# Last eight states of a selective scan summed on TensorE, in a changed order of the tail

## Chip, cores and metric

One Trainium2 chip, all 8 cores, one launch. Each core computes one half (256 tokens) of one of four sequences; no core waits for another. The metric is device time in microseconds (us) of the slowest core.

## What is computed

```python
def _ssm_forward(hidden_states, z, ...):          # a selective scan: 512 channels, 16 states
    u = silu(xc + conv_b[None, :, None])
    delta = softplus(einsum('er,brl->bel', dt_proj_w, dt_lo) + dt_proj_b[None, :, None])
    A = -exp(A_log)
    def step(state, xs):
        d_t, B_t, C_t, u_t = xs
        state = state * exp(d_t[..., None] * A) + (d_t * u_t)[..., None] * B_t[:, None, :]
        y_t = einsum('ben,bn->be', state, C_t)     # the sum over 16 states
        return (state, y_t)
    y = y + D[None, :, None] * u
    y = y * silu(z)
    return swapaxes(y, 1, 2)

x = x + _ssm_forward(ctx_1024, _layernorm(x), ...)
x = x + einsum('bsi,oi->bso', _layernorm(x), ternary_quantize(weight)) + bias
```

## The kernel before

The order of work on every engine is written out by hand, with semaphores between the engines; an engine takes its instructions in that order. Everything is float32.

The 512 channels are four tiles (`et` 0 to 3) of 128 partitions. A tile has 16 states, taken in 8 pairs (`PN` = 2) or 4 groups (`GN` = 4); over all tiles there are 64 states (`k`), 32 pairs and 16 groups. A core has 256 own tokens (`OWN`) and 256 tokens ahead of them. For every state the tokens ahead are folded into one starting value:

- TensorE makes the early drive of a pair (`make_early_drive`, L613, matmuls at L627) in one of two halves of `early_drive`; ScalarE makes the early decay (L457);
- VectorE multiplies and adds them up (`sum_early`, L797, L805), one state at a time. `early_drive` has room for two pairs, so the early drive of a pair waits for VectorE's early sums of the pair two before it.

Then, for the own tokens:

- GpSimd makes the drive of a group (L327), ScalarE the decay (L471), VectorE adds the starting values (L813) and runs the recurrence over a pair (`scan`, L826);
- a group's states are weighted with C on GpSimd (`weight`, L331, L340), except groups 3, 7, 11 and 15, which VectorE weights pair by pair (L839);
- TensorE sums the weighted states over a tile into the bank `y_sum` by matmuls with the identity (`sum_states`, L637, L647), behind a skip term (`add_skip`, L631, L635) that opens the tile's sum and waits for the y of the tile before it, as that frees the bank;
- VectorE multiplies the sum with the gate (`take_y`, L862, L873); the residual is added on GpSimd for tiles 0 and 1 (L348), on VectorE for tiles 2 and 3 (L860).

TensorE's loop over the pairs (L704 to L725) issues in step `pair` the early drive of `pair` and then the sum of `pair - 8` (`SUM_LAG`); steps 32 to 35 have only sums. In the steps of `FEED_AT` it also issues a `feed` (L666), a matmul of the second layer that needs the finished x1 of one tile.

VectorE's loop (L919 to L950) runs over the states; the third y (tile 2) and its residual stand in it behind the early sum of state 62 (`DVE_SLOT`, slot 14 of the last tile).

The last two groups, 14 and 15 (eight states, pairs 28 to 31), are not summed by TensorE: `PE_PAIRS` ends its loop at pair 27, and VectorE adds them in `add_late` (L843 to L854: 1024, 512 and 256 wide) and joins them to `y_sum` at L871.

```python
for t in range(TT):
    for e in range(ET - 1):
        turn_x1(t, e)
feed(0, ET - 2)
for e in range(ET - 1):
    feed(1, e)
```

These lines (L729 to L734) follow TensorE's loop: x1 of the first three tiles is transposed into two banks for the statistics of the second layer norm. VectorE takes the statistics (six at L960 for the first three tiles, two at L963 for the last one, which TensorE transposes once its residual is there, L675), then mean and variance (L966), the reciprocal root (L888 to L894, with ScalarE's L479 and L481), and scales the second layer's product (L977, one operation for each 128 tokens; each waits for the last feed of its bank, L670). Two transfers write the output.

Of the kernel before, what the change touches and what calls it, by code (L numbers as in the profile page):

```python
# [22 lines left out]
ALU = mybir.AluOpType  # L23
# [5 lines left out]
OWN = L // HALVES  # L29
BEFORE = L - OWN  # L30
# [16 lines left out]
SUM_LAG = 8  # L47
WEIGHT_LAG = 3
DVE_GROUPS = (3, 7, 11, 15)
LATE_GROUPS = 2  # L50
LATE_SLOTS = [group % WEIGHTED_RING for group in range(GROUPS - LATE_GROUPS, GROUPS)]
LATE_ADDS = LATE_GROUPS - 1 + GN.bit_length()
PE_PAIRS = PAIRS - LATE_GROUPS * PG
RESIDUAL_AT = (9, 13)
ROWS_ORDER = (("b", 0), ("b", 1), ("c", 0), ("b", 2), ("b", 3), ("c", 1), ("c", 2), ("c", 3))
RSTD_AT = 3
# [11 lines left out]


ACT_SLOT = {"exponent": 6, "logarithm": 7, "own_delta": 11, "copy_duT": 14}  # L70
DVE_SLOT = {"log_max": 7, "delta": 8, "du": 9, "reach": 9, "take_y": 14}

ACT_FIRST = {"own_delta": 1, "seed": 2, "ternary": {3: 1, 7: 2, 11: 3}}
SIGMOID_AT = (19, 21, 23, 26)
# [1 line left out]
PE_FIRST = {"ternary": {1: (1, (2, 3)), 2: (2, (0, 1)), 3: (2, (2, 3)), 5: (3, (0, 1, 2, 3))}}  # L76
TAP_ORDER = ((0, 1), (0, 2), (0, 3), (1, 1), (1, 2), (1, 3), (2, 1), (2, 2), (3, 1), (2, 3), (3, 2), (3, 3))
PE_SLOT = {"project_dt": 2, "turn_du": 7}
FEED_AT = (29, 33)


def by_dve(pair):

    return sum(q // PG in DVE_GROUPS for q in range(pair))


def by_pool(group):

    return sum(g not in DVE_GROUPS for g in range(group))


def build(nc, w_and_ctx_h, small_h, w_dt_h, w_ffn, rows, xT, b_ff, out):
    with ExitStack() as ctx:  # L93
# [6 lines left out]
        def sem(name):  # L100
            return ctx.enter_context(nc.semaphore(name))
# [145 lines left out]
        s_centred = sem("s_centred")  # L247
        s_sigma = sem("s_sigma")
        s_gate = sem("s_gate")
        s_late = sem("s_late")  # L250
        s_y = sem("s_y")
        s_x1T = sem("s_x1T")
        s_x1T_late = sem("s_x1T_late")
# [56 lines left out]
        def _(pool):  # L310
# [20 lines left out]
            def weight(group):  # L331

                et, g = group // NG, group % NG
                if group in DVE_GROUPS:
                    return
                pool.wait_ge(s_scan, PG * (group + 1))
                if et == 0:
                    pool.wait_ge(ld_c[g], 16)
                slot = weighted[:, group % WEIGHTED_RING]
                pool.tensor_tensor(slot, slot, c_rows[:, g * GN:(g + 1) * GN, :],  # L340
                                   ALU.mult).then_inc(s_pool_weighted, 1)

            def add_residual(et):

# [234 lines left out]
        def _(pe):  # L579
# [57 lines left out]
            def sum_states(pair):  # L637
                et, p = pair // NP, pair % NP
                group = pair // PG
                if p == 0:  # L640
                    add_skip(et)
                if group in DVE_GROUPS:
                    pe.wait_ge(s_dve_weighted, by_dve(pair + 1))
                else:
                    pe.wait_ge(s_pool_weighted, by_pool(group + 1))
                for i in range(PN):
                    last = pe.matmul(y_sum[:, 0:OWN], ident, weighted[:, group % WEIGHTED_RING, pair % PG * PN + i, :],  # L647
                                     start=False, stop=((p == NP - 1 or pair == PE_PAIRS - 1) and i == PN - 1))
                last.then_inc(s_summed, 1)

            def turn_ternary(k, blocks):
# [14 lines left out]
            def feed(t, e):  # L666
                pe.matmul(fed_banks[t], x1T[:, e, t * P:(t + 1) * P], ternary[:, e, :], start=(e == 0), stop=False)  # L667

            def feed_last(t):
                pe.matmul(fed_banks[t], x1T[:, ET - 1, t * P:(t + 1) * P], ternary[:, ET - 1, :], start=False,  # L670
                          stop=True).then_inc(s_fed, 1)
# [29 lines left out]
            turn_ternary(1, (0, 1))  # L701
            turn_du(0)

            for pair in range(PE_PAIRS + SUM_LAG):  # L704
                et, p = pair // NP, pair % NP
                if pair < PAIRS:
                    make_early_drive(pair)
                if et + 1 < ET:
                    if p == PE_SLOT["project_dt"]:
                        project_dt(et + 1)  # L710
                    if p == PE_SLOT["turn_du"]:
                        turn_du(et + 1)
                if et == 0 and p in PE_FIRST["ternary"]:
                    turn_ternary(*PE_FIRST["ternary"][p])
                for e, at in enumerate(FEED_AT):
                    if pair == at:
                        if e == 0:
                            pe.wait_ge(s_duT, ET)
                        pe.wait_ge(s_x1T, e + 1)
                        feed(0, e)  # L720
                if pair == SUM_LAG:
                    pe.wait_ge(s_ternary_copied, ET)
                    pe.wait_ge(s_diag_d, ET)
                if pair >= SUM_LAG:
                    sum_states(pair - SUM_LAG)  # L725

            pe.wait_ge(s_x1T_late, 1)
            pe.wait_ge(s_started, GROUPS)
            for t in range(TT):  # L729
                for e in range(ET - 1):  # L730
                    turn_x1(t, e)
            feed(0, ET - 2)
            for e in range(ET - 1):
                feed(1, e)  # L734
            pe.wait_ge(s_x1T_late, 2)
            for t in range(TT):
                turn_x1(t, ET - 1)
            for t in range(TT):
                feed_last(t)

        @block.vector
        def _(dve):
# [97 lines left out]
                                  decay[:, pair % DECAY_RING, :].rearrange("p (n t) -> p n t", n=PN),  # L840
                                  c_rows[:, PN * p:PN * (p + 1), :], ALU.mult).then_inc(s_dve_weighted, 1)

            def add_late():  # L843

                first, second = [weighted[:, slot] for slot in LATE_SLOTS]
                dve.wait_ge(s_pool_weighted, by_pool(GROUPS))
                dve.wait_ge(s_dve_weighted, by_dve(PAIRS))
                dve.tensor_tensor(first, first, second, ALU.add).then_inc(s_late, 1)  # L848
                states = GN
                while states > 1:  # L850
                    states //= 2
                    dve.wait_ge(s_late, (GN // states).bit_length() - 1)
                    dve.tensor_tensor(first[:, 0:states, :], first[:, 0:states, :], first[:, states:2 * states, :],  # L853
                                      ALU.add).then_inc(s_late, 1)  # L854

            def add_residual(et):

                dve.wait_ge(s_y, et + 1)
# [1 line left out]
                dve.tensor_tensor(x1T[:, et, :], x1T[:, et, :], y[:, et, :], ALU.add).then_inc(s_x1T_late, 1)  # L860

            def take_y(et):  # L862
                if et == ET - 1:
                    add_late()
                dve.wait_ge(s_summed, min(NP * (et + 1), PE_PAIRS))
                dve.wait_ge(s_gate, et // 2 + 1)
                source = y_sum[:, 0:OWN]
                if et == ET - 1:
                    source = y[:, et, :]
                    dve.wait_ge(s_late, LATE_ADDS - 1)  # L870
                    dve.tensor_tensor(source, y_sum[:, 0:OWN], weighted[:, LATE_SLOTS[0], 0, :], ALU.add).then_inc(s_late, 1)  # L871
                    dve.wait_ge(s_late, LATE_ADDS)
                dve.tensor_tensor(y[:, et, :], source, gate[:, et, BEFORE:], ALU.mult).then_inc(s_y, 1)  # L873

            def gate_moments(tiles):

# [41 lines left out]

            for k in range(STEPS + SCAN_LAG + 1):  # L919
                et, n, _, _ = place(k)  # L920
                if k < STEPS:
                    sum_early(k)
                if k >= SCAN_LAG and k - SCAN_LAG < STEPS:
                    lagged = k - SCAN_LAG
                    if lagged % GN == 0:
                        start_group(lagged // GN)
                    if lagged % PN == PN - 1:
                        scan(lagged // PN)
                if k > SCAN_LAG and (k - SCAN_LAG) % PN == 0:
                    pair = (k - SCAN_LAG) // PN - 1  # L930
                    if pair // PG in DVE_GROUPS:
                        weight(pair)
                if et + 1 < ET:
                    if n == DVE_SLOT["log_max"]:
                        log_max(et + 1)
                    if n == DVE_SLOT["delta"]:
                        round_off(et + 1)
                        make_delta(et + 1)
                    if n == DVE_SLOT["du"]:
                        make_du(et + 1)  # L940
                    if n == DVE_SLOT["reach"]:
                        make_reach(et + 1)
                if et == 0 and n == DVE_FIRST["diagonal"]:
                    dve.wait_ge(s_b_copied, 1)
                    dve.wait_ge(s_mask, 1)
                    diagonal(NG - 1)
                if et > 0 and et <= ET - 1 and n == DVE_SLOT["take_y"]:
                    take_y(et - 1)
                    if et == ET - 1:
                        add_residual(et - 1)  # L950

            take_y(ET - 1)
            add_residual(ET - 1)

            for t in range(TT):
                dve.wait_ge(s_x1_turned, TT)
                if t > 0:
                    dve.wait_ge(s_x1_early, TT - t)
                for e in range(ET - 1):
                    dve.bn_stats(x1_stats[:, t, e, :], x1_banks[t][:, e * P:(e + 1) * P]).then_inc(s_stats[1], 1)  # L960
            for t in range(TT):
                dve.wait_ge(s_x1, TT)
                dve.bn_stats(x1_stats[:, t, ET - 1, :], y_sum[:, t * P:(t + 1) * P]).then_inc(s_stats[1], 1)  # L963
# [57 lines left out]
```

## Time and profile before

| what | value |
|---|---|
| median of 3 runs (lowest, highest) | 125.3 us (124.61, 125.32) |
| the profiled execution's own time | 125.31 us |
| its span, slowest core (core 3) | 123.5 us (all cores: 121.3 to 123.5) |
| granted TensorE clock, mean of core 3 | 0.949 |
| busy: TensorE matmul, VectorE, ScalarE, GpSimd | 82%, 85%, 69%, 67% of the span |

All rows below are of core 3. Times count from the first instruction of that core; the execution's own time is 1.81 us longer than the span. TensorE's matmuls are pipelined: the rows overlap, and the distance from start to start is what one costs in a stream. A float32 matmul shows as two records, so a pair of states is four. PE is TensorE, PEld its weight load, DVE VectorE, ACT ScalarE, POOL GpSimd.

### The profile page before, as it was taken

How to read it: one execution, taken by the hardware profiler on the slowest of the kernel's cores; microseconds unless marked ns; L12 is line 12 of the kernel's file. 1: busy time of each engine (PE TensorE's matmuls, PEld its weight loads, DVE VectorE, ACT ScalarE, POOL GpSimd, SP SyncE). 2: the span in 40 equal slices, each digit the busy share in tenths (PEclk: the TensorE clock that was granted, in tenths of full speed). 3: DMA queues.
4: the chain of work that ended last, by engine and by line, in shares of the span. 5: the costliest groups of instructions: out<-in, count | busy, mean ns of one | idle time of the engine just before them, and what ended most of it. 6: DMA issues, size and time to landing. Idle time of an engine off the chain costs nothing. (4 is left out here: it accounts for less than half of the span.)

```text
span 123.5 us, 1551 instructions; the slowest of 8 cores (121.3 to 123.5 us)
## 1 busy us (share of the span) xinstructions
PE 101.8 (82%) x420; PEld 71.1 (58%) x420; DVE 104.5 (85%) x270; ACT 85.4 (69%) x197; POOL 82.5 (67%) x54
## 2 busy tenths in 40 slices
PE   6869999895999645999966999956999899699540
PEld 6324463484787434777854586834688577585110
DVE  2015794999969999669999999999999999999991
ACT  4020699995999679999997999943999895201020
POOL 0053000098594899999999999997999995375030
PEclk9985999999999995599999999999999999999996
DMA  3938880067999995000000000000000000000004
GB/s 103 173 142 184 197 291 8 11 73 107 293 159 324 352 179 135 1 0 5 0 0 0 0 3 0 0 3 0 0 3 5 0 0 3 0 0 0 0 0 170
DMA packets 3947, 9.03 MB, mean 73 GB/s; under 512 B 305, under 2 KB 1233, under 8 KB 3938
## 3 DMA queue, kind: packets, MB, share of 16 engines
q1 hardware_dynamic: 3938, 8.93, 29.1%
q8 instruction: 3, 0.05, 0.1%
q14 instruction: 6, 0.05, 0.1%
HBM read 8.37 MB, written 0.56 MB: 72 GB/s over the span
## 5 line engine op out<-in xcount | busy, mean ns | idle before, releaser
L627 PE MATMUL early_drive<-diag_b,duT 128*128 128x256 f32 x128 | 35.2, 402 | 9.5 <-DVE early_decay L805 7.4
L327 POOL TENSOR_TENSOR drive<-du,b_rows 128x1024 f32<-128x1024 f32 x16 | 38.0, 2385 | 4.5 <-DMA b_rows<-bc_scratch 3.7
L627 PEld LDWEIGHTS early_drive<-diag_b,duT 128*128 128x128 f32 x128 | 24.1, 198 | 16.6 <-DVE early_decay L805 9.3
L457 ACT ACTIVATE early_decay<-reach,a_pos 128x256 f32<-128x256 f32 x64 | 31.6, 496 | 0.0
L471 ACT ACTIVATE decay<-own_delta,a_pos 128x256 f32<-128x256 f32 x64 | 29.5, 462 | 2.2 <-DVE weighted L826 1.7
L340 POOL TENSOR_TENSOR weighted<-weighted,c_rows 128x1024 f32<-128x1024 f32 x12 | 28.3, 2356 | 3.9 <-DVE weighted L826 3.8
L647 PE MATMUL y_sum<-weighted,small 128*128 128x256 f32 x112 | 29.5, 390 | 0.0
L826 DVE TENSOR_TENSOR_SCAN weighted<-decay,drive 128x512 f32<-128x512 f32 x24 | 29.2, 1217 | 0.0
L805 DVE SCALAR_TENSOR_TENSOR early_decay<-early_decay,early_drive 128x256 f32<-128x256 f32 x64 | 25.6, 412 | 2.4 <-PE early_drive L627 2.1
L647 PEld LDWEIGHTS y_sum<-weighted,small 128*128 128x128 f32 x112 | 21.5, 195 | 5.3 <-issue 1.7
L749 DVE SCALAR_TENSOR_TENSOR conv<-decay,small,conv 128x511 f32<-128x511 f32 (+2 forms) x9 | 6.6, 747 | 8.9 <-ACT conv L409 8.7
L826 DVE TENSOR_TENSOR_SCAN decay<-decay,drive 128x512 f32<-128x512 f32 x8 | 9.8, 1226 | 0.1
L591 PE MATMUL decay<-w_and_ctx 128*128 128x512 f32 x12 | 8.2, 824 | 1.6 <-DMA w_and_ctx<-in_w_and_ctx 1.6
L380 POOL TENSOR_SCALAR neg_mean_w<-row_sum 128x4 f32<-128x4 f32 x1 | 0.2, 223 | 13.8 <-DVE abs_w L908 13.8
L409 ACT ACTIVATE conv<-decay,small 128x512 f32<-128x512 f32 x3 | 2.3, 780 | 9.8 <-PE decay L591 9.8
L805 DVE DVE_READ_ACCUMULATOR early_decay<-early_decay,early_drive 128x1 f32 x64 | 9.0, 140 | 0.0
L400 POOL TENSOR_TENSOR x1b<-x1b,ff_bias 128x384 f32<-128x384 f32 x2 | 2.7, 1349 | 5.8 <-ACT x1b L575 5.8
L591 PEld LDWEIGHTS decay<-w_and_ctx 128*128 128x128 f32 x12 | 2.8, 257 | 6.4 <-DMA w_and_ctx<-in_w_and_ctx 3.8
L442 ACT ACTIVATE own_delta<-proj 128x255 f32<-128x255 f32 x4 | 1.5, 384 | 7.0 <-DVE reach L794 6.3
L313 POOL TENSOR_TENSOR diag_b<-masked_ident,b_turned 128x1024 f32<-128x1024 f32 x3 | 5.6, 1897 | 0.4 <-ACT b_turned L533 0.4
L839 DVE TENSOR_TENSOR weighted<-decay,c_rows 128x512 f32<-128x512 f32 x8 | 5.6, 698 | 0.1
L376 POOL TENSOR_SCALAR masked_ident<-small 128x128 f32<-128x128 f32 x1 | 0.6, 611 | 7.1 <-DMA small<-in_small 7.1
(114 smaller groups left out, 150.2 us busy)
## 6 DMA issues: line engine op xcount, KB each, us to landing
b_rows<-bc_scratch SPq DMA_DIRECT2D x4, 512.0 KB, 10.6
c_rows<-bc_scratch SPq DMA_DIRECT2D x4, 512.0 KB, 14.5
w_ff<-in_w_ffn SPq DMA_DIRECT2D x1, 1024.0 KB, 7.4
gate<-in_rows SPq DMA_DIRECT2D x1, 1024.0 KB, 10.5
w_and_ctx<-in_w_and_ctx SPq DMA_DIRECT2D x2, 320.0 KB, 4.5
x1T<-in_xT SPq DMA_DIRECT2D x1, 512.0 KB, 18.7
out<-x1b SPq DMA_DIRECT2D x2, 256.0 KB, 2.1
w_and_ctx<-in_w_and_ctx SPq DMA_DIRECT2D x1, 384.0 KB, 6.3
```

What stands on the lines that cost most here:

```text
L313: pool.tensor_tensor(diag_b[:, g], masked_ident[:].unsqueeze(1).unsqueeze(1).broadcast_to([P, CH, GN, P]), b_turned[:, :, g * GN:(g + 1) * ...
L327: pool.tensor_tensor(drive[:, group % DRIVE_RING], du[:, et % 2, BEFORE:].unsqueeze(1).broadcast_to([P, GN, OWN]), b_rows[:, g * GN:(g + 1 ...
L340: pool.tensor_tensor(slot, slot, c_rows[:, g * GN:(g + 1) * GN, :], ALU.mult).then_inc(s_pool_weighted, 1)
L457: act.activation(early_decay[:, k % EARLY_RING, :], reach[:, et % 2, :], ACT.Exp, scale=a_pos[:, et, n:n + 1]).then_inc(s_early_decay, 1)
L471: last = act.activation(decay[:, pair % DECAY_RING, half:half + OWN], own_delta[:, et % 2, :], ACT.Exp, scale=a_pos[:, et, n:n + 1])
L591: last = pe.matmul(in_banks[e], w_in[e][:, k, :], cT[:, k, :], start=(k == 0), stop=(k == KM - 1))
L627: last = pe.matmul(early_drive[:, pair % 2, c * PN * P:(c + 1) * PN * P], duT[:, et % 2, c, :], diag_b[:, g, c, j:j + PN, :].rearrange("p ...
L647: last = pe.matmul(y_sum[:, 0:OWN], ident, weighted[:, group % WEIGHTED_RING, pair % PG * PN + i, :], start=False, stop=((p == NP - 1 or p ...
L749: dve.scalar_tensor_tensor(conv[:, e, k:], in_banks[e][:, 0:L - k], taps[:, e, DC - 1 - k:DC - k], conv[:, e, k:], ALU.mult, ALU.add).then ...
L805: dve.scalar_tensor_tensor(faded, faded, 1.0, driven, ALU.mult, ALU.mult, accum_out=start[:, k:k + 1]).then_inc(s_start, 1)
L826: dve.tensor_tensor_scan(state, decay[:, pair % DECAY_RING, :], drive[:, group % DRIVE_RING, j:j + PN, :].rearrange("p n t -> p (n t)"), 0 ...
L839: dve.tensor_tensor(weighted[:, group % WEIGHTED_RING, j:j + PN, :], decay[:, pair % DECAY_RING, :].rearrange("p (n t) -> p n t", n=PN), c ...
```

## The change

TensorE now sums all 32 pairs. `add_late` and the join at L871 are gone; the gate reads `y_sum` directly for the last tile too. TensorE's sums keep the lag of 8 up to step 27; from step 28 on a table gives them, two pairs in some steps and none in step 30. The feeds move: the first from step 29 to 27, the second from 33 to 31, the third into step 33. The third y moves on VectorE from slot 14 to slot 12 of the last tile. Behind TensorE's loop the sums of pairs 28 to 31 follow the transposes, with the feeds of the second bank around them. VectorE takes the six statistics of the first three tiles ahead of the last y. GpSimd's weighting of group 14 is issued in two halves, one for each pair, with a wait and a signal for each.

```diff
-LATE_GROUPS = 2
...
-PE_PAIRS = PAIRS - LATE_GROUPS * PG
+SPLIT_GROUP = GROUPS - 2
+SUMS_AT = {28: (20, 21), 29: (22, 23), 30: (), 31: (24,), 32: (25,), 33: (26, 27)}
+FEED_LATE_AT = 33
...
-DVE_SLOT = {"log_max": 7, "delta": 8, "du": 9, "reach": 9, "take_y": 14}
+DVE_SLOT = {"log_max": 7, "delta": 8, "du": 9, "reach": 9, "take_y": 14, "last_take_y": 12}
...
-FEED_AT = (29, 33)
+FEED_AT = (27, 31)
...
-                pool.wait_ge(s_scan, PG * (group + 1))
...
+                for first, last in ((0, PN), (PN, GN)) if group == SPLIT_GROUP else ((0, GN),):
+                    pool.wait_ge(s_scan, PG * group + last // PN)
+                    slot = weighted[:, group % WEIGHTED_RING, first:last, :]
+                    pool.tensor_tensor(slot, slot, c_rows[:, g * GN + first:g * GN + last, :],
+                                       ALU.mult).then_inc(s_pool_weighted, 1)
...
-                if pair >= SUM_LAG:
-                    sum_states(pair - SUM_LAG)
-
-            pe.wait_ge(s_x1T_late, 1)
+                if pair == FEED_LATE_AT:
+                    pe.wait_ge(s_x1T_late, 1)
+                    feed(0, ET - 2)
+                for summed in SUMS_AT.get(pair, (pair - SUM_LAG,) if pair >= SUM_LAG else ()):
+                    sum_states(summed)
+
             pe.wait_ge(s_started, GROUPS)
             for t in range(TT):
                 for e in range(ET - 1):
                     turn_x1(t, e)
-            feed(0, ET - 2)
-            for e in range(ET - 1):
-                feed(1, e)
+            feed(1, 0)
+            for pair in range(SUMS_AT[max(SUMS_AT)][-1] + 1, PAIRS):
+                sum_states(pair)
+            feed(1, 1)
             pe.wait_ge(s_x1T_late, 2)
             for t in range(TT):
                 turn_x1(t, ET - 1)
-            for t in range(TT):
-                feed_last(t)
+            feed_last(0)
+            feed(1, 2)
+            feed_last(1)
...
             def take_y(et):
-                if et == ET - 1:
-                    add_late()
-                dve.wait_ge(s_summed, min(NP * (et + 1), PE_PAIRS))
+                dve.wait_ge(s_summed, NP * (et + 1))
...
-            take_y(ET - 1)
-            add_residual(ET - 1)
...
                 for e in range(ET - 1):
                     dve.bn_stats(x1_stats[:, t, e, :], x1_banks[t][:, e * P:(e + 1) * P]).then_inc(s_stats[1], 1)
+            take_y(ET - 1)
+            add_residual(ET - 1)
```

TensorE's order from the early drive of pair 29 to the last sum of the loop, before (L627 early drive, L647 sums, L667 feed, L635 skip term):

```order
L627 MATMUL early_drive<-diag_b,duT 128x256 x2
L667 MATMUL proj<-ternary,x1T 128x512
L647 MATMUL y_sum<-weighted,small 128x256 x2
L627 MATMUL early_drive<-diag_b,duT 128x256 x2
L647 MATMUL y_sum<-weighted,small 128x256 x2
L627 MATMUL early_drive<-diag_b,duT 128x256 x2
L647 MATMUL y_sum<-weighted,small 128x256 x2
L635 MATMUL y_sum<-u,diag_d 128x256
L647 MATMUL y_sum<-weighted,small 128x256 x2
L667 MATMUL proj<-ternary,x1T 128x512
L647 MATMUL y_sum<-weighted,small 128x256 x6
```

In the piece above each early drive is followed by one pair of sums. The same engine and place in the changed program, from the sums of step 28 on (L626 early drive, L634 skip term):

```order
L647 MATMUL y_sum<-weighted,small 128x256 x4
L626 MATMUL early_drive<-diag_b,duT 128x256 x2
L647 MATMUL y_sum<-weighted,small 128x256 x4
L626 MATMUL early_drive<-diag_b,duT 128x256 x4
L667 MATMUL proj<-ternary,x1T 128x512
L634 MATMUL y_sum<-u,diag_d 128x256
L647 MATMUL y_sum<-weighted,small 128x256 x4
L667 MATMUL proj<-ternary,x1T 128x512
L647 MATMUL y_sum<-weighted,small 128x256 x4
```

Sums 20 to 23 moved ahead of the last two early drives, in pairs, and the skip term now has a feed ahead of it.

TensorE's end before, from the transposes of the first three tiles (L675 to `early_drive` and `start`) to the last feeds (L670):

```order
L675 MATMUL early_drive<-small,x1T 128x128 x3
L675 MATMUL start<-small,x1T 128x128 x3
L667 MATMUL proj<-ternary,x1T 128x512
L667 MATMUL early_drive<-ternary,x1T 128x512 x3
L675 MATMUL y_sum<-small,x1T 128x128 x2
L670 MATMUL proj<-ternary,x1T 128x512
L670 MATMUL early_drive<-ternary,x1T 128x512
```

And in the changed program, from the same transposes on:

```order
L675 MATMUL early_drive<-small,x1T 128x128 x3
L675 MATMUL start<-small,x1T 128x128 x3
L667 MATMUL early_drive<-ternary,x1T 128x512
L647 MATMUL y_sum<-weighted,small 128x256 x8
L667 MATMUL early_drive<-ternary,x1T 128x512
L675 MATMUL y_sum<-small,x1T 128x128 x2
L670 MATMUL proj<-ternary,x1T 128x512
L667 MATMUL early_drive<-ternary,x1T 128x512
L670 MATMUL early_drive<-ternary,x1T 128x512
```

Eight matmuls (pairs 28 to 31) stand between the transposes, with one feed ahead of them and one behind, and one feed stands between the last feeds of the two banks.

VectorE's end before, from the last scan (L826) to the late statistics (L963):

```order
L826 SCALAR_TENSOR_TENSOR decay<-decay,drive 128x512
L839 TENSOR_TENSOR weighted<-decay,c_rows 128x512
L848 TENSOR_TENSOR weighted<-weighted 128x1024
L853 TENSOR_TENSOR weighted<-weighted 128x512
L853 TENSOR_TENSOR weighted<-weighted 128x256
L871 TENSOR_TENSOR y<-y_sum,weighted 128x256
L873 TENSOR_TENSOR y<-y,gate 128x256
L860 TENSOR_TENSOR x1T<-x1T,y 128x256
L960 BN_STATS x_stats<-early_drive 128x6 x3
L960 BN_STATS x_stats<-start 128x6 x3
L963 BN_STATS x_stats<-y_sum 128x6 x2
```

And in the changed program (L830 scan, L843 weighting, L940 and L946 statistics, L856 gate, L851 residual):

```order
L830 SCALAR_TENSOR_TENSOR decay<-decay,drive 128x512
L843 TENSOR_TENSOR weighted<-decay,c_rows 128x512
L940 BN_STATS x_stats<-early_drive 128x6 x3
L940 BN_STATS x_stats<-start 128x6 x3
L856 TENSOR_TENSOR y<-y_sum,gate 128x256
L851 TENSOR_TENSOR x1T<-x1T,y 128x256
L946 BN_STATS x_stats<-y_sum 128x6 x2
```

Four adds are gone, and the six statistics stand ahead of the gate.

## Rows read from the trace of the kernel before

**Rows 1.** Chain of waits, its end: start us, us, engine and line.

```profile
111.17 0.70 DVE weighted L839
...
111.97 1.24 DVE weighted L848
...
113.23 1.38 DVE weighted L853
...
115.19 0.44 DVE y L871
...
115.65 0.44 DVE y L873
...
116.45 1.28 DVE x_stats L960 x6
```

**Rows 2.** Timeline of VectorE: start us, us, line, operation, out<-in, count.

```profile
103.31 0.39 DVE L805 SCALAR_TENSOR_TENSOR early_decay<-early_decay,early_drive 128x256 f32<-128x256 f32 x1
...
103.63 0.20 DVE L813 TENSOR_TENSOR drive<-start,drive 128x4 f32<-128x4 f32 x1
...
105.50 0.45 DVE L873 TENSOR_TENSOR y<-y_sum,gate 128x256 f32<-128x256 f32 x1
...
116.11 0.42 DVE L860 TENSOR_TENSOR x1T<-x1T,y 128x256 f32<-128x256 f32 x1
...
117.64 0.48 DVE L963 BATCH_NORM_STATS2 x_stats<-y_sum 128x6 f32<-128x128 f32 x2
...
120.28 0.74 DVE L977 SCALAR_TENSOR_TENSOR x1b<-early_drive,rstd,x1b 128x512 f32<-128x512 f32 x1
```

**Rows 3.** Timeline of TensorE from 94 us; in brackets idle before, and its releaser.

```profile
94.51 1.03 PE L627 MATMUL early_drive<-diag_b,duT 128*128 128x256 f32 x4
...
96.83 1.13 PE L627 MATMUL early_drive<-diag_b,duT 128*128 128x256 f32 x4 [0.43 <-DVE early_decay L805]
...
106.00 0.70 PE L635 MATMUL y_sum<-u,diag_d 128*128 128x256 f32 x2 [1.04 <-DVE y L873]
106.54 1.03 PE L647 MATMUL y_sum<-weighted,small 128*128 128x256 f32 x4
107.40 1.02 PE L667 MATMUL proj<-ternary,x1T 128*128 128x512 f32 x2
108.26 2.75 PE L647 MATMUL y_sum<-weighted,small 128*128 128x256 f32 x12
110.85 0.49 PE L675 MATMUL early_drive<-small,x1T 128*128 128x128 f32 x3
...
111.51 1.02 PE L667 MATMUL proj<-ternary,x1T 128*128 128x512 f32 x2
...
116.58 0.44 PE L675 MATMUL y_sum<-small,x1T 128*128 128x128 f32 x2 [1.48 <-DVE x1T L860]
116.86 1.02 PE L670 MATMUL proj<-ternary,x1T 128*128 128x512 f32 x2
```

**Rows 4.** Timeline of GpSimd, its last weighting.

```profile
107.96 2.35 POOL L340 TENSOR_TENSOR weighted<-weighted,c_rows 128x1024 f32<-128x1024 f32 x1 [2.14 <-DVE weighted L826]
```

**Rows 5.** Windows: length, busy PE, PEld, DVE, ACT, POOL, granted clock, DMA.

```profile
50.00:51.00 1.00, 1.00 (x4) 0.82 (x3) 1.00 (x6) 1.00 (x3) 1.00 (x2) 0.50 0.00 0
...
102.50:104.90 2.40, 2.40 (x12) 1.83 (x10) 2.40 (x7) 1.24 (x3) 1.43 (x1) 1.00 0.01 3
104.90:106.00 1.10, 0.07 (x1) 0.00 (x0) 1.06 (x5) 0.71 (x2) 0.93 (x1) 1.00 0.00 0
...
114.60:116.60 2.00, 0.52 (x3) 0.02 (x1) 1.77 (x5) 0.00 (x0) 0.00 (x0) 1.00 0.00 0
```

**Rows 6.** Timeline of TensorE around 50 us.

```profile
47.57 2.08 PE L627 MATMUL early_drive<-diag_b,duT 128*128 128x256 f32 x4 [1.45 <-ACT duT L448]
...
50.29 1.91 PE L647 MATMUL y_sum<-weighted,small 128*128 128x256 f32 x4
52.00 1.51 PE L627 MATMUL early_drive<-diag_b,duT 128*128 128x256 f32 x4
```

More of the change, by code:

```diff
@@ L49 @@
 DVE_GROUPS = (3, 7, 11, 15)
-LATE_GROUPS = 2
-LATE_SLOTS = [group % WEIGHTED_RING for group in range(GROUPS - LATE_GROUPS, GROUPS)]
-LATE_ADDS = LATE_GROUPS - 1 + GN.bit_length()
-PE_PAIRS = PAIRS - LATE_GROUPS * PG
+SPLIT_GROUP = GROUPS - 2
+SUMS_AT = {28: (20, 21), 29: (22, 23), 30: (), 31: (24,), 32: (25,), 33: (26, 27)}
+FEED_LATE_AT = 33
 RESIDUAL_AT = (9, 13)
@@ L249, in build @@
         s_gate = sem("s_gate")
-        s_late = sem("s_late")
         s_y = sem("s_y")
@@ L335, in weight @@
                     return
-                pool.wait_ge(s_scan, PG * (group + 1))
                 if et == 0:
                     pool.wait_ge(ld_c[g], 16)
-                slot = weighted[:, group % WEIGHTED_RING]
-                pool.tensor_tensor(slot, slot, c_rows[:, g * GN:(g + 1) * GN, :],
-                                   ALU.mult).then_inc(s_pool_weighted, 1)
+                for first, last in ((0, PN), (PN, GN)) if group == SPLIT_GROUP else ((0, GN),):
[3 more added lines that the diff above has]
+                                       ALU.mult).then_inc(s_pool_weighted, 1)
             def add_residual(et):
@@ L644, in sum_states @@
                 else:
-                    pe.wait_ge(s_pool_weighted, by_pool(group + 1))
+                    split = int(group == SPLIT_GROUP and pair % PG == PG - 1)
+                    pe.wait_ge(s_pool_weighted, by_pool(group + 1) + split)
                 for i in range(PN):
                     last = pe.matmul(y_sum[:, 0:OWN], ident, weighted[:, group % WEIGHTED_RING, pair % PG * PN + i, :],
-                                     start=False, stop=((p == NP - 1 or pair == PE_PAIRS - 1) and i == PN - 1))
+                                     start=False, stop=(p == NP - 1 and i == PN - 1))
                 last.then_inc(s_summed, 1)
@@ L702, in _ @@
             turn_du(0)
-            for pair in range(PE_PAIRS + SUM_LAG):
+            for pair in range(max(SUMS_AT) + 1):
                 et, p = pair // NP, pair % NP
@@ L841, in weight @@
                                   c_rows[:, PN * p:PN * (p + 1), :], ALU.mult).then_inc(s_dve_weighted, 1)
[L843 to L854, printed above, removed]
             def add_residual(et):
@@ L862, in take_y @@
             def take_y(et):
-                if et == ET - 1:
-                    add_late()
-                dve.wait_ge(s_summed, min(NP * (et + 1), PE_PAIRS))
+                dve.wait_ge(s_summed, NP * (et + 1))
                 dve.wait_ge(s_gate, et // 2 + 1)
[L867 to L873, printed above, removed]
+                dve.tensor_tensor(y[:, et, :], y_sum[:, 0:OWN], gate[:, et, BEFORE:], ALU.mult).then_inc(s_y, 1)
             def gate_moments(tiles):
@@ L946, in _ @@
                     diagonal(NG - 1)
-                if et > 0 and et <= ET - 1 and n == DVE_SLOT["take_y"]:
+                if et > 0 and k < STEPS and n == DVE_SLOT["take_y" if et < ET - 1 else "last_take_y"]:
                     take_y(et - 1)
```

## Prediction, before the change was run

> **What bounds the kernel now.** I read the chain of waits first, then the timelines of VectorE and TensorE over the last 30 us, then the clock by stretch. Everything happens after 94 us: the diff leaves every instruction before TensorE's step 27 where it was. In the chain's end [rows 1] the reader is to see that from the last weighting (L839, 111.17 us) on it lies on VectorE alone: the adds that replace TensorE's sums (L848 1.24, L853 1.38, and a short one), y_sum joined to them (L871 0.44), the gate (L873 0.44), the residual, and six x1 statistics (L960, 1.28) that need nothing of all this. In VectorE's timeline [rows 2] the marks are: the residual of the last tile starts at 116.11, the late statistics at 117.64, the second output operation at 120.28. In TensorE's timeline [rows 3] the same stretch has holes: 0.43 us before 96.83, 1.04 before 106.00 (waiting for the third y), 1.48 before 116.58. Between the holes it is back to back: twelve records of the sums take 108.26 to 110.85, which is 0.216 us each and 0.863 for a pair of states. So VectorE bounds the end, and TensorE has about 3 us free there, half of it behind its last sums.
>
> The sum is made against the profiled execution, 125.31 us (span 123.5, 1.81 around it); the median of the three runs is 125.3, so a difference carries over.
>
> **The change, part by part.**
>
> *Four pairs from VectorE to TensorE.* VectorE loses L848, the two L853 and L871: from 111.97 to the start of the gate at 115.65, 3.68 us [rows 1]. TensorE gains four pairs, 4 x 0.863 = 3.45 us [rows 3]. These are almost the same size, so what counts is where TensorE stands when it gets to them.
>
> *TensorE's new order.* I walk it from the early drive of pair 27, which starts at 94.51 [rows 3] as before. A pair of early drives takes what a pair of sums takes (same shape, 1.03 for four records in both rows): 0.863. A feed takes 0.86 (107.40 to 108.26). The six transposes take 0.66 (110.85 to 111.51). The skip term is two records; behind a wait it took 0.54 (106.00, the next row of its line of work at 106.54), back to back two records are 0.43. I take 0.43, because it no longer waits, and keep 0.54 as the other bound. Then:
> early drive 27 at 94.51, feed (0,0) 95.37, sum 19 96.23, early drive 28 97.10, sums 20 and 21 97.96, early drive 29 99.69, sums 22 and 23 100.55, early drive 30 102.27, early drive 31 103.14, feed (0,1) 104.00, skip 104.86, sums 24 and 25 105.29, feed (0,2) 107.02, sums 26 and 27 107.88, six transposes 109.61, feed (1,0) 110.27, sums 28 to 31 from 111.13 to 114.58.
> In all 5 early drives and 13 sums (18 x 0.863 = 15.54), 4 feeds (3.44), the skip (0.43) and the transposes (0.66): 20.07 us with no hole. The last record starts at 114.36 and lasts 0.38 (a row of four is 1.03, three spacings and one record), so y_sum is complete at 114.74.
>
> *Is each wait on the way met?* The third y moves from behind the early sum of state 62 to behind that of state 60: from 105.50 to 103.71, right after the small add of 103.63 [rows 2]. It waits for sum 23, done by 102.27 + 0.17 = 102.44; behind it on VectorE stand three early sums and the last four scans, so a late sum would push all of them, but it has 1.2 us to spare. It ends at 104.16, and TensorE comes to the skip at 104.86: the hole of 1.04 is closed from the other side. The feed in step 27 fills the hole of 0.43 (early drive 28 waited for VectorE until 96.83 and is now issued at 97.10). The tightest place is early drive 30: it ends at 102.27 + 0.65 + 0.38 = 103.30, and VectorE wants it at 103.31. A miss there delays VectorE, not TensorE, and VectorE has slack later. The last weighting ends at 111.87, sum 31 wants it at 113.72. The third y and its residual add no work on VectorE, they only stand earlier in its order.
>
> *GpSimd's weight in halves.* Whole, it ran 107.96 to 110.31 [rows 4], released by its second scan. Sum 28 is not issued before 111.13, so even the whole operation would be in time by 0.8. A half is not in the trace: between half of 2.35 (1.18) and all of it. The first half can start a scan earlier than the whole did, so the second starts at 107.96 as before and ends between 109.1 and 110.3, some tenths later where a slow first half holds it up; sum 29 needs it at 111.99. What hides it is TensorE's own lateness. Without that, sums 28 to 30 would have to be through when the last weighting ends, at 111.87, so from 109.28 on, and the whole operation would be 1.0 late. As I have TensorE late, the split gives nothing and costs nothing.
>
> *Six statistics ahead of y.* They start when the last weighting is done (111.87) and the transposes are (110.27 plus a fraction): 111.9 to 113.1, using the 1.19 between their start and the late ones (116.45 to 117.64). So from 113.1 VectorE **waits for TensorE** until 114.74 + 0.05 (the gap between the end of the third y, 105.95, and the skip at 106.00) = 114.79. That is the new wait, 1.7 us long.
>
> *The end.* The gate takes 0.46 to the residual's start (115.65 to 116.11): residual at 115.25 instead of 116.11, a gain of 0.86. Before, the six statistics hid the transposes of the last tile, so the late statistics came 1.53 after the residual's start. Now they come behind the transposes: 0.47 to their start (116.11 to 116.58), 0.44 for them, 0.04 to the reader, 0.95. That gains 0.58 more. The late statistics start at 116.20 instead of 117.64: **1.44 us** earlier. From there the operations are the same. TensorE has three feeds left instead of two: behind the transposes at 115.72 they run from 116.00 (0.28 as between 116.58 and 116.86) [rows 3] and the last ends at 118.74; the second output operation would come at 120.28 - 1.44 = 118.84, so 0.1 covers it. 125.31 - 1.44 = **123.9 us**.
>
> *How full TensorE is.* From 102.5 to 104.9 TensorE's matmul rows fill 2.40 of 2.40 us and its weight loads 1.83, 76% [rows 5]. The starts say that it is full: twelve sums in a row keep the 0.216 of any four, so a longer stream does not close up. The Trainium skill (Perfetto Trace Analysis, Identifying the Most-Contended Engine) says that matmul busy time is a bad measure since matmuls are pipelined, and that the share of weight loads is to be used. By that rule a quarter of TensorE would be free and the result would be that of the second rival; by the starts it is the 123.9 above.
>
> **The rivals.**
> - *The handovers cost.* TensorE goes from one kind of work to another 14 times in the walk. Before, early drive 28, issued late, had rows of 1.13 instead of 1.03 [rows 3], and the skip 0.54 instead of 0.43. If the five early drives (0.5) and the skip (0.1) each lose that in the new order too, y_sum is 0.6 later: a gain of 0.84 and 124.5 us, within 1%. For it: the sums in pairs end a moment before the next early drive's states come free. Against: by my walk every wait is met before its matmul's turn, and rows in the same stream show 1.03.
> - *TensorE is not the bound.* If it closes up and the last sum follows its weighting, y comes at 113.1, right behind the six statistics, 1.69 earlier than forecast: 122.2 us. For it: weight loads fill 76% where matmul rows are solid [rows 5]. Against: the spacing of the starts.
> - *The clock falls* (the slower side). From 50 to 51 us the granted clock was 0.50 [rows 5], the lower level of 1.2 GHz, behind a hole of 1.45 us [rows 6]; a pair then took 1.71 (50.29 to 52.00) instead of 0.863. Each such pair in the walk costs 0.85: 1.7 pairs eat the gain, 3.2 make the kernel slower by over 1%, and a fall as long as these rows show (47.57 to 52.00, half of 4.43) costs 2.2: 125.31 - 1.44 + 2.2 = 126.1 us. For it: TensorE's end now bounds. Against: the tail had holes of 1.04 and 1.48 and kept clock 1.00 [rows 5], and the walk has none.
>
> **How the numbers follow.** Forecast 0.58, handovers 0.27, TensorE not the bound 0.10, clock 0.05. A measurement of this kernel tells about 1% (1.25 us) from no change; the forecast's 1.44 is only just over that, and its own terms (skip 0.11, the margin of 0.1 at the output, 0.04 here and there) reach 0.3 either way, so I give 0.45 of its 0.58 to faster and 0.13 to the same. Faster 0.45 + 0.10 = 0.55, same 0.13 + 0.27 = 0.40, slower 0.05. The range holds forecast and handovers and, as the three runs of before lie 0.7 apart, some of that on both sides, and most of the way to the second rival: 122.7 to 124.9.
>
> **What would show it.** Right: no hole on TensorE from about 97 to 115.5; the skip within 0.2 of 104.9 and not waiting for y; VectorE idle for 1.4 to 1.9 before the last gate, released by a sum; both halves on GpSimd done before sum 28 starts; some 0.5 idle before the late statistics. Wrong: the last gate right behind the six statistics (second rival); early drives of 1.13 all along (first); a clock under 1.00 after 94 us (third); VectorE waiting for early drives by more than some tenths, which would mean that the catching up starves it; the second output operation waiting for the last feed.

## The result and the profile after

| | before | after |
|---|---|---|
| median of 19 runs each (lowest) | 124.9 us (124.03) | 124.11 us (123.13) |
| ratio, 95% interval | | 0.9927 (0.9903 to 0.9952) |
| profiled execution, its span (core 3) | 125.31, 123.5 us | 123.91, 122.1 us |

The ratio is that of the executions in the faster of two states that this program shows (two of the changed kernel's 19, of 131.78 and 125.22 us, are in the slower one), so it differs a little from the ratio of the medians.

The forecast of 123.9 us is 0.2 from the median, but the forecast was a difference: 1.44 us (1.15%) came out as 0.9 us (0.73%; by the interval 0.6 to 1.2). "No change" lies outside this interval, but the gain is within the 1% to which the prediction gave the chance "the same" (0.40), and not on the side that it held likelier (faster, 0.55). That the time itself comes so near is luck: from the 124.9 that the kernel before shows here, 1.44 less would be 123.5.

The two profiled executions lie 1.40 us apart, which flatters the forecast: in the slowest core, step 27 of TensorE starts 0.28 earlier after (94.23) than before (94.51 in [rows 3]), and nothing ahead of it was changed. So I use one measure for all that follows, **the tail**: from the start of the early drive of pair 27 to the start of the second output operation. Before, it is 94.51 to 120.28 [rows 2, 3], 25.77 us. After, it is 94.23 to 118.87, 24.64 us. The change gained 1.13 in the tail, where the prediction has 1.44; 0.31 is missing.

The chain's end of the changed kernel, to compare with [rows 1] (start us, us, engine and line):

```profile
110.14 0.86 PE early_drive L667 x2
111.00 3.47 PE y_sum L647 x16
114.47 0.02 issue
114.49 0.44 DVE y L856
114.93 0.02 issue
114.95 0.71 DVE x1T L851
115.67 0.04 issue
115.71 0.45 PE y_sum L675 x2
116.16 0.02 issue
116.19 0.50 DVE x_stats L946 x2
```

The reader is to see that the end no longer lies on VectorE's adds but on sixteen records of TensorE's sums, 0.217 each; and one row that looks wrong, the last residual (L851) at 0.71, where the same 128x256 add took 0.42 before (116.11 in [rows 2]).

VectorE's timeline, for [rows 2]:

```profile
103.74 0.42 DVE L856 TENSOR_TENSOR y<-y_sum,gate 128x256 f32<-128x256 f32 x1
104.20 1.62 DVE L851 TENSOR_TENSOR x1T<-x1T,y 128x256 f32<-128x256 f32 x1
105.75 0.41 DVE L809 SCALAR_TENSOR_TENSOR early_decay<-early_decay,early_drive 128x256 f32<-128x256 f32 x1
...
113.03 0.68 DVE L940 BATCH_NORM_STATS2 x_stats<-early_drive 128x6 f32<-128x128 f32 x3
113.63 0.68 DVE L940 BATCH_NORM_STATS2 x_stats<-start 128x6 f32<-128x128 f32 x3
114.49 0.42 DVE L856 TENSOR_TENSOR y<-y_sum,gate 128x256 f32<-128x256 f32 x1 [0.18 <-PE y_sum L647]
114.95 0.70 DVE L851 TENSOR_TENSOR x1T<-x1T,y 128x256 f32<-128x256 f32 x1
116.19 0.50 DVE L946 BATCH_NORM_STATS2 x_stats<-y_sum 128x6 f32<-128x128 f32 x2 [0.53 <-PE y_sum L675]
```

Both residuals are stretched, the third to 1.62. The wait in front of the last gate is there and is released by TensorE's sums, but it is 0.18 long and not 1.7: VectorE reaches the statistics at 113.03 instead of 111.9.

GpSimd's timeline beside it shows with what they coincide:

```profile
103.19 2.35 POOL L339 TENSOR_TENSOR weighted<-weighted,c_rows 128x1024 f32<-128x1024 f32 x1 [1.34 <-DVE weighted L830]
107.38 1.27 POOL L339 TENSOR_TENSOR weighted<-weighted,c_rows 128x512 f32<-128x512 f32 x1 [1.83 <-DVE weighted L830]
109.21 1.27 POOL L339 TENSOR_TENSOR weighted<-weighted,c_rows 128x512 f32<-128x512 f32 x1 [0.56 <-DVE weighted L830]
...
114.38 0.99 POOL L399 TENSOR_TENSOR x1b<-x1b,ff_bias 128x384 f32<-128x384 f32 x1 [2.57 <-ACT x1b L574]
```

The weighting of group 13 runs to 105.54 and the third residual ends at 105.82; the second bias add (L399) runs to 115.37 and the last residual ends at 115.65. Each time VectorE's add ends 0.28 after GpSimd's operation.

TensorE, for [rows 3] and [rows 5]; first its timeline, then the windows (length, busy PE, PEld, DVE, ACT, POOL, granted clock, DMA):

```profile
94.23 1.03 PE L626 MATMUL early_drive<-diag_b,duT 128*128 128x256 f32 x4
...
101.99 1.89 PE L626 MATMUL early_drive<-diag_b,duT 128*128 128x256 f32 x8
103.72 1.02 PE L667 MATMUL proj<-ternary,x1T 128*128 128x512 f32 x2
104.58 0.59 PE L634 MATMUL y_sum<-u,diag_d 128*128 128x256 f32 x2
105.01 1.89 PE L647 MATMUL y_sum<-weighted,small 128*128 128x256 f32 x8
...
110.84 3.62 PE L647 MATMUL y_sum<-weighted,small 128*128 128x256 f32 x16
114.29 1.02 PE L667 MATMUL early_drive<-ternary,x1T 128*128 128x512 f32 x2
115.71 0.44 PE L675 MATMUL y_sum<-small,x1T 128*128 128x128 f32 x2 [0.40 <-DVE x1T L851]
```

```profile
94.23:114.29 20.06, 20.06 (x89) 16.12 (x89) 19.84 (x48) 10.35 (x25) 13.20 (x8) 1.00 0.00 1
```

From the early drive of pair 27 to the end of the sums TensorE takes 20.06 us without a hole, at a granted clock of 1.00; the prediction has 20.07. The skip comes 10.35 after the start and waits for nothing.

### The profile page after: what moved, and what is told of

The parts are those of the page before. It is cut to its first block and busy times, and to the rows that moved or that the text cites. A ratio compares the mean times of both kernels' runs of the same rounds, so it can differ in the third digit from the quotient of the medians.

```text
span 122.1 us, 1578 instructions; the slowest of 8 cores (119.9 to 122.1 us)
## 1 busy us (share of the span) xinstructions
PE 100.6 (82%) x436; PEld 71.5 (59%) x436; DVE 103.0 (84%) x266; ACT 85.1 (70%) x197; POOL 82.2 (67%) x55
## 5 line engine op out<-in xcount | busy, mean ns | idle before, releaser
L626 PE MATMUL early_drive<-diag_b,duT 128*128 128x256 f32 x128 | 33.5, 388 | 10.7 <-DVE early_decay L809 8.6
L626 PEld LDWEIGHTS early_drive<-diag_b,duT 128*128 128x128 f32 x128 | 23.1, 190 | 17.0 <-DVE early_decay L809 10.1
L647 PE MATMUL y_sum<-weighted,small 128*128 128x256 f32 x128 | 32.0, 381 | 0.7 <-POOL weighted L339 0.7
L339 POOL TENSOR_TENSOR weighted<-weighted,c_rows 128x1024 f32<-128x1024 f32 (+1 forms) x13 | 28.4, 2188 | 4.1 <-DVE weighted L830 4.1
L830 DVE TENSOR_TENSOR_SCAN weighted<-decay,drive 128x512 f32<-128x512 f32 x24 | 29.2, 1217 | 0.0
L647 PEld LDWEIGHTS y_sum<-weighted,small 128*128 128x128 f32 x128 | 23.9, 190 | 6.9 <-issue 2.2
L830 DVE TENSOR_TENSOR_SCAN decay<-decay,drive 128x512 f32<-128x512 f32 x8 | 9.8, 1225 | 0.1
L590 PE MATMUL decay<-w_and_ctx 128*128 128x512 f32 x12 | 6.0, 622 | 2.2 <-DMA w_and_ctx<-in_w_and_ctx 2.2
L843 DVE TENSOR_TENSOR weighted<-decay,c_rows 128x512 f32<-128x512 f32 x8 | 5.6, 699 | 0.1
L590 PEld LDWEIGHTS decay<-w_and_ctx 128*128 128x128 f32 x12 | 2.1, 193 | 5.6 <-DMA w_and_ctx<-in_w_and_ctx 4.2
L690 PE MATMUL proj<-u,small 128*48 128x512 f32 x8 | 4.2, 611 | 0.9 <-ACT u L413 0.8
```

The costliest lines, as they stand in the source:

```text
L339: pool.tensor_tensor(slot, slot, c_rows[:, g * GN + first:g * GN + last, :], ALU.mult).then_inc(s_pool_weighted, 1)
L590: last = pe.matmul(in_banks[e], w_in[e][:, k, :], cT[:, k, :], start=(k == 0), stop=(k == KM - 1))
L626: last = pe.matmul(early_drive[:, pair % 2, c * PN * P:(c + 1) * PN * P], duT[:, et % 2, c, :], diag_b[:, g, c, j:j + PN, :].rearrange("p ...
L830: dve.tensor_tensor_scan(state, decay[:, pair % DECAY_RING, :], drive[:, group % DRIVE_RING, j:j + PN, :].rearrange("p n t -> p (n t)"), 0 ...
L843: dve.tensor_tensor(weighted[:, group % WEIGHTED_RING, j:j + PN, :], decay[:, pair % DECAY_RING, :].rearrange("p (n t) -> p n t", n=PN), c ...
```

## Experiments

The theory: a VectorE operation with both operands in SBUF can't run beside a GpSimd operation; the two residuals are the only such ones that meet GpSimd in this stretch, and their stretching (0.28 at the end, 1.2 at the third) is what the forecast lacks. Rivals: the last residual is longer for another reason, or the missing 0.31 lies in the order of the sums, the split or the statistics. All edits are to the changed kernel. A tail is that of the slowest core in one profiled execution; in every kernel here all eight cores show the same tail within 0.03. All timed ratios are to the kernel before. The timed intervals are nearly as wide as the effects, so the tails carry the verdicts.

### e1: the second bias add behind the last residual

```diff
                 pool.wait_ge(s_x1_early, i + 1)
+                if i == TT - 1:
+                    pool.wait_ge(s_x1T_late, 2)
```

> GpSimd's second bias add waits for the last residual. Measure: the tail, from the early drive of pair 27 to the start of the second output operation (changed kernel: 94.23 to 118.87, 24.64 us). Theory (VectorE's residual, an add of two SBUF operands, waits for the GpSimd operation that runs beside it): the last residual takes 0.42 instead of 0.70, the tail is 24.36, ratio to the kernel before 0.9905 against 0.9927. Rival (the residual is slow for another reason, such as TensorE's or ScalarE's traffic): 0.70 stays, tail 24.64.

Tail 94.28 to 118.66, 24.38; ratio to before 0.9877 (0.9839 to 0.9915). VectorE, and GpSimd's bias add (its line is L401 here):

```profile
104.24 1.65 DVE L853 TENSOR_TENSOR x1T<-x1T,y 128x256 f32<-128x256 f32 x1
...
115.01 0.43 DVE L853 TENSOR_TENSOR x1T<-x1T,y 128x256 f32<-128x256 f32 x1
```

```profile
115.58 0.99 POOL L401 TENSOR_TENSOR x1b<-x1b,ff_bias 128x384 f32<-128x384 f32 x1 [3.72 <-DVE x1T L853]
```

The add whose neighbour was taken away is back at 0.43; the third residual, left beside the weighting, is still 1.65. The theory holds for the end, and the tail's gain is 1.39, 0.05 from the forecast's 1.44.

### e2: the third residual on GpSimd

```diff
-RESIDUAL_AT = (9, 13)
+RESIDUAL_AT = (9, 13, 16)
...
-                    pe.wait_ge(s_x1T_late, 1)
+                    pe.wait_ge(s_x1T, ET - 1)
                     feed(0, ET - 2)
...
-            pe.wait_ge(s_x1T_late, 2)
+            pe.wait_ge(s_x1T_late, 1)
...
-                    if et == ET - 1:
-                        add_residual(et - 1)
```

> The third residual goes from VectorE to GpSimd, behind the weighting of group 13. Theory (port wait, TensorE bounds the end): VectorE's six statistics start 1.5 us earlier, so its wait before the last gate grows from 0.18 to about 1.7; the second bias add of GpSimd comes earlier too and no longer meets the last residual, which takes 0.42; tail 24.36, ratio 0.9905. Rival (VectorE bounds the end): the last gate comes earlier by more than 1 us, tail 23.4, ratio 0.983.

Tail 93.35 to 117.71, 24.36; ratio 0.9873 (0.9832 to 0.9915). On GpSimd the residual takes 0.73. VectorE's end:

```profile
113.61 0.42 DVE L856 TENSOR_TENSOR y<-y_sum,gate 128x256 f32<-128x256 f32 x1 [1.84 <-PE y_sum L647]
114.07 0.43 DVE L851 TENSOR_TENSOR x1T<-x1T,y 128x256 f32<-128x256 f32 x1
```

With the whole residual gone from VectorE (1.62), the predicted wait is there (1.84), and GpSimd's bias add falls into it and is over before the residual. The rival, in which an earlier VectorE moves the end, fell: the gate waits for TensorE.

### e3 and e4: the split undone, with and without e2

```diff
-                for first, last in ((0, PN), (PN, GN)) if group == SPLIT_GROUP else ((0, GN),):
+                for first, last in ((0, PN), (PN, GN)) if group < 0 else ((0, GN),):
...
-                    split = int(group == SPLIT_GROUP and pair % PG == PG - 1)
+                    split = 0
```

> The split of GpSimd's weighting of group 14 is undone. The prediction's step (the split gives nothing): sum 28 is issued as before, tail 24.64, ratio 0.9927. Theory (the stretched third residual makes VectorE's scans 1.2 late, and so the weighting): the whole weighting ends near 111.6 where sum 28 wants it at 110.84, sums 28 to 31 come 0.76 later, 0.28 of which comes back as the last residual then runs alone: tail 25.1, ratio 0.9966.

> The split undone and the third residual on GpSimd. Theory: without the stretched residual the whole weighting ends near 109.9, before sum 28 wants it; the split is worth nothing here: tail 24.36 as with the residual on GpSimd alone, ratio 0.9905. Rival (the split is worth its 0.5 whatever the residual does): tail 24.85 or more, ratio 0.9945.

e3: tail 94.78 to 120.05, 25.27; ratio 0.9956 (0.9915 to 0.9997). e4: tail 94.12 to 118.49, 24.37; ratio 0.9909 (0.9872 to 0.9945). The sums in e3, then GpSimd's whole weighting there:

```profile
112.19 3.72 PE L647 MATMUL y_sum<-weighted,small 128*128 128x256 f32 x16 [0.63 <-POOL weighted L339]
```

```profile
109.78 2.35 POOL L339 TENSOR_TENSOR weighted<-weighted,c_rows 128x1024 f32<-128x1024 f32 x1 [3.67 <-DVE weighted L830]
```

With the split undone alone, TensorE waits in front of its last sums; the tail is 0.63 longer than the change's (somewhat more than the 25.1 expected), and 0.89 longer than e1's, whose last residual is free of GpSimd as here. The stretched third residual holds back the scan that releases the weighting. With that residual on GpSimd the whole weighting starts at 107.43, 13.31 after early drive 27 instead of 15.00, and the split is worth nothing (24.37 against 24.36). "The split gives nothing" was right for a VectorE in time, and wrong for the one that this change makes. (e4 takes the whole residual off VectorE and not its stretch alone.)

### e5 and e6: the third y left at slot 14; no catching up

```diff
-DVE_SLOT = {"log_max": 7, "delta": 8, "du": 9, "reach": 9, "take_y": 14, "last_take_y": 12}
+DVE_SLOT = {"log_max": 7, "delta": 8, "du": 9, "reach": 9, "take_y": 14, "last_take_y": 14}
```

```diff
-SUMS_AT = {28: (20, 21), 29: (22, 23), 30: (), 31: (24,), 32: (25,), 33: (26, 27)}
+SUMS_AT = {35: (27,)}
```

(In e6 the lag of 8 holds to the end.)

> The third y is put back to slot 14, all else changed. Theory (TensorE's end is the bound, so the closed hole before the skip term is the gain): TensorE reaches the skip term at 104.6 and waits for y until 105.7, the hole is back with 1.1 to 1.2, the last gate comes that much later, 0.28 comes back as the residuals run beside no GpSimd operation: tail 25.5 to 25.6, ratio 1.000. Rival (the place of the third y doesn't matter, the four pairs moved off VectorE do): tail 24.64, ratio 0.9927.

> TensorE's sums keep the lag of 8 to the end of the loop, all else changed. Theory: sum 23 is done only near 104.8, the third y waits for it on VectorE for about 1.1, the skip term comes 0.77 later than in the changed kernel; 0.28 comes back at the last residual: tail 25.1, ratio 0.9966. Rival (the catching up is not needed): tail 24.64, ratio 0.9927. Second rival (catching up costs, as it holds the early drives up): tail under 24.5.

e5: tail 94.28 to 120.18, 25.90; ratio 1.0009 (0.9977 to 1.0041). e6: tail 94.00 to 119.36, 25.36; ratio 0.9989 (0.9951 to 1.0026). The skip term in e5:

```profile
106.06 0.70 PE L634 MATMUL y_sum<-u,diag_d 128*128 128x256 f32 x2 [1.26 <-DVE y L856]
```

and in e6, behind two late early drives:

```profile
100.04 1.12 PE L626 MATMUL early_drive<-diag_b,duT 128*128 128x256 f32 x4
...
101.87 1.13 PE L626 MATMUL early_drive<-diag_b,duT 128*128 128x256 f32 x4
...
105.24 0.70 PE L634 MATMUL y_sum<-u,diag_d 128*128 128x256 f32 x2 [0.52 <-DVE y L856]
```

Either half of the new order alone leaves no gain that the timing can tell: the skip waits for y in both, in e5 because VectorE comes to y late, in e6 because the sum that y needs is late (VectorE itself waits 1.43 for it). In both kernels the last residual is free of GpSimd (0.42, 0.43), so they compare with e1's 24.38. e5 loses 1.52, some 0.3 more than expected: the skip comes 11.78 after early drive 27 instead of 10.35 (1.43), and its row is 0.70 instead of 0.59. The third y, which starts 10.99 after early drive 27 before, starts 11.27 after it in e5, so VectorE is 0.3 late here too. e6 loses 0.98, more than expected: the skip comes 11.24 after early drive 27 instead of 10.35 (0.89), and its row is 0.70 too. Of the 0.89, 0.2 lies in the two early drives: from the start of each to the next row it is 0.96 and 0.97, where the others have 0.86. That is the price of which the first rival spoke. VectorE's last operation on the early sums for which each of the two waits ends 0.06 and 0.05 ahead of it:

```profile
99.84 0.14 DVE L809 DVE_READ_ACCUMULATOR early_decay<-early_decay,early_drive 128x1 f32 x1
...
101.68 0.14 DVE L809 DVE_READ_ACCUMULATOR early_decay<-early_decay,early_drive 128x1 f32 x1
```

For the early drive ahead of them (98.32) that operation ended 0.21 before, at 98.11, and its row is 1.03. So the price falls where the release comes at the last moment, and the timeline shows no idle time in front of it. In the order of the change all five early drives take 0.86 to 0.87 from start to start.

### e7: the six statistics back behind the last y and residual

```diff
+            take_y(ET - 1)
+            add_residual(ET - 1)
             for t in range(TT):
                 dve.wait_ge(s_x1_turned, TT)
...
-            take_y(ET - 1)
-            add_residual(ET - 1)
```

> The six statistics go back behind the last y and residual. By the prediction's sum they bring 0.58 (0.95 instead of 1.53 from the residual to the late statistics): tail 25.2, ratio 0.997. Theory (port wait): behind y they also keep GpSimd's second bias add away from the last residual, which takes 0.42: only 0.3 is lost, tail 24.95, ratio 0.995.

Tail 95.17 to 120.06, 24.89; ratio 0.9949 (0.9904 to 0.9993). The gate waits 1.38, the last residual takes 0.42. So the move is worth 0.25 in the change as it is, and 0.51 against e1, close to the 0.58 of the forecast. The difference is the stretch, which the move itself brings. ScalarE's copy ahead of the second bias add, in the timeline of the changed kernel, waits for the statistics:

```profile
113.81 0.49 ACT L574 ACTIVATE x1b<-early_drive 128x384 f32<-128x384 f32 x1 [3.14 <-DVE x_stats L940]
```

So earlier statistics bring GpSimd's add (114.38) beside the residual.

### e8: e2, and the feed ahead of the last sums moved behind them

```diff
-            feed(1, 0)
             for pair in range(SUMS_AT[max(SUMS_AT)][-1] + 1, PAIRS):
                 sum_states(pair)
+            feed(1, 0)
             feed(1, 1)
```

> The third residual on GpSimd, and the first feed of the second bank behind sum 31 instead of ahead of sum 28. Theory (TensorE's end is the bound and has 0.4 free behind its sums): sums 28 to 31 end 0.86 earlier, the transposes of the last tile wait for two feeds instead of for the residual, net 0.56: tail 24.1, ratio 0.988. Rival (the feed only changes places with the wait): tail 24.36, ratio 0.9905.

Tail 93.81 to 117.84, 24.03; ratio 0.9822 (0.9765 to 0.988), median 122.94 us against 124.82: a version faster than both kernels. TensorE's end, then VectorE's:

```profile
109.56 3.62 PE L647 MATMUL y_sum<-weighted,small 128*128 128x256 f32 x16
113.01 1.88 PE L667 MATMUL early_drive<-ternary,x1T 128*128 128x512 f32 x4
114.73 0.38 PE L675 MATMUL y_sum<-small,x1T 128*128 128x128 f32 x2
```

```profile
113.22 0.42 DVE L856 TENSOR_TENSOR y<-y_sum,gate 128x256 f32<-128x256 f32 x1 [1.00 <-PE y_sum L647]
113.67 0.42 DVE L851 TENSOR_TENSOR x1T<-x1T,y 128x256 f32<-128x256 f32 x1
115.15 0.49 DVE L944 BATCH_NORM_STATS2 x_stats<-y_sum 128x6 f32<-128x128 f32 x2 [1.05 <-PE y_sum L675]
```

Counted from early drive 27, the gate comes 0.85 earlier than in e2 (19.41 instead of 20.26), which is a feed's 0.86, but only 0.33 of it arrives (24.36 to 24.03): two feeds now stand ahead of the last transposes, and VectorE waits 1.05 for those instead of 0.53. The expectation's net of 0.56 was too much; from e2's 24.36 it would have made 23.80, so its 24.1 was not the sum of its own terms. TensorE bounds the end: what stands ahead of its last sums delays them in full, and what is put behind them is paid again in part, ahead of the transposes.

## Why the prediction was right, and where it was not

- **TensorE's walk: right.** 20.06 us against 20.07, the skip 10.35 after the start in both, no wait at it. The second rival (TensorE closes up, 122.2) fell: sixteen sums keep 0.217 per record. The Trainium skill (Perfetto Trace Analysis, Identifying the Most-Contended Engine) judges TensorE's headroom not by matmul busy time but by the share of its peak rate that is reached and by the busy share of weight loads. For the weight loads the trace does not agree: in 94.23 to 114.29 they fill 16.12 of 20.06 us, 80%, and the other fifth was not to be had, as e8's gate came 0.85 earlier for 0.86 of work moved out of its way.
- **The first rival (handovers, 124.5): fell as a mechanism** (rows of 1.03, a skip that waits for nothing). Its price shows in another order (e6), and the timed 0.9 lies near its 0.84, but by another road.
- **The third rival (clock): fell**; the granted clock is 1.00 in the whole stretch.
- **The failed step** is this sentence of the prediction: "The third y and its residual add no work on VectorE, they only stand earlier in its order", and with it the 0.47 that the sum takes from the last residual's start to the transposes, which came out as 0.76 (114.95 to 115.71). The two adds took 1.62 and 0.70 instead of 0.42. Before, both stood in gaps of GpSimd (the third at 105.98, behind the weighting that ended at 105.83 and ahead of that of [rows 4]); the move put one beside a weighting and the other beside the bias add. At the end this costs 0.28 directly, and e1 and e2, each of which takes GpSimd away from the last residual in another way, show 24.38 and 24.36, a gain of 1.39 to 1.41: the forecast's 1.44 less 0.03 to 0.05.
- **The new wait of 1.7 us: its place was right, its size not** (0.18), mostly for the same reason: the third residual holds VectorE for 1.2 more. Some 0.3 was lost ahead of it, at what the prediction called the tightest place: the third y starts 9.51 after early drive 27, where the prediction has 9.20. With the residual on GpSimd the wait is 1.84 (e2) and 1.86 (e4).
- **The split: "gives nothing" failed as built** (0.63, e3) and held with the third residual off VectorE (e4).
- **The statistics: 0.58 was 0.25 as built**, 0.51 without the collision that they cause (e7 against the change and against e1).
- **Between the tail's 1.13 and the timed 0.9** these runs can tell no difference: 1.13 lies in the interval of 0.6 to 1.2.

## What to carry to other kernels

Before you move an operation in time, read which operands are in SBUF and what GpSimd does at the new place: an add of 0.42 us became 1.62 with no wait shown, only a longer row. Two edits that each close one side of a hole (a reader earlier, a writer ahead) may be worth little or nothing alone (0.41 of tail is left in e6, none in e5), so price them together. When the bound passes from one engine to another, whatever still stands ahead of its last work on the new one is the next thing to move, here a feed of 0.86, of which 0.33 reached the end.

## What the runs showed of the hardware

In these runs a VectorE add of two SBUF operands was held up for as long as a GpSimd operation that began before it still ran. The 256-wide add ended 0.28 us after GpSimd's operation at both residuals of the changed kernel, and at a third place in e5, where the first half of the weighting ran beside it:

```profile
106.04 1.07 DVE L851 TENSOR_TENSOR x1T<-x1T,y 128x256 f32<-128x256 f32 x1
```

```profile
103.25 3.58 POOL L339 TENSOR_TENSOR weighted<-weighted,c_rows 128x1024 f32<-128x1024 f32 x2 [1.34 <-DVE weighted L830]
```

(103.25 + 3.58 = 106.83, and 106.04 + 1.07 = 107.11.) VectorE's other operations beside GpSimd in the tail read at most one operand from SBUF. One of these, the weighting L843 (`decay` is in PSUM, `c_rows` in SBUF), keeps its time: in the changed kernel it took 0.72 inside a GpSimd weighting, well ahead of the tail, and 0.69 beside none:

```profile
51.39 0.72 DVE L843 TENSOR_TENSOR weighted<-decay,c_rows 128x512 f32<-128x512 f32 x1
...
112.42 0.69 DVE L843 TENSOR_TENSOR weighted<-decay,c_rows 128x512 f32<-128x512 f32 x1
```

```profile
50.63 2.35 POOL L339 TENSOR_TENSOR weighted<-weighted,c_rows 128x1024 f32<-128x1024 f32 x1
```

The Trainium skill (SBUF — State Buffer, Who interferes with whom) says that a VectorE instruction with two SBUF inputs contends with a GpSimd instruction that reads SBUF, that the pair of ports they share is an exclusive lock, and that the order of issue decides who blocks. The rows agree in both directions. In the kernel before, GpSimd paid first, in a row that could have warned:

```profile
112.34 1.70 POOL L400 TENSOR_TENSOR x1b<-x1b,ff_bias 128x384 f32<-128x384 f32 x1 [2.03 <-ACT x1b L575]
...
117.80 0.99 POOL L400 TENSOR_TENSOR x1b<-x1b,ff_bias 128x384 f32<-128x384 f32 x1 [3.75 <-ACT x1b L575]
```

The same bias add takes 0.99 alone and 1.70 at 112.34, where VectorE's L848 of [rows 1], whose inputs are both in SBUF, had begun at 111.97. Then VectorE paid: the first add of L853, which starts at 113.23 beside this bias add, is 512 wide and took 1.38, more than the 1.24 of L848, which is 1024 wide. It ended 0.57 after the bias add (114.61 and 114.04). The prediction took 1.38 as the price of that add, so the warning stood in its own rows.
